# Quarters 1 and 3 of two cross attentions: exponentials taken per head from PSUM, and the constants of an opening moved

### Which function is being tuned?

```python
# both cross attentions, per head; q from the normed x, k and v from the 77 rows of the context
scores = (q @ k.T) * 8 ** -0.5              # 128 x 77
scores = scores + mask                      # L0_xattn only
p = softmax(scores, axis=-1)
x = x + (p @ v) @ Wo + bo
```

### Which lines change?

Quarters 1 and 3 of `L0_xattn` and of `L1_xattn` go into `SHIFTED`: for these eight quarters (two blocks, two streams) the subtraction on VectorE is gone, and four exponentials from PSUM stand in place of one from SBUF. In `L0_xattn` the negated maximum and the exponentials read the masked scores in the bank. The split of the router's pair constants into three bf16 parts (five small VectorE operations) goes from the opening of stream 0's `L0_xattn` to stream 1's `L0_xattn`, behind its norm, one operation to a step. The mean of the sampling constants (two VectorE operations) and the six GpSimd operations that make `onehot` go to the opening of `L1_ffn_weights`. `TURNS` and `HUMS` have new contents; stream 0's `HUMS` has 71 ones (67 before), stream 1's 29 (35 before).

```diff
-SHIFTED = {"L1_attn": (0, 1, 2, 3), "L2_attn": (0, 1, 2, 3)}
+SHIFTED = {"L1_attn": (0, 1, 2, 3), "L2_attn": (0, 1, 2, 3), "L1_xattn": (1, 3), "L0_xattn": (1, 3)}
...
-TURNS = [[0, 1, 1, 1, 3, 3, 1, 2, 3, 3, 1, 6, 1, 1, 4, 1, 1, 1, 1, 7, 4, 2, 1, 1, 1, 1, 1, 1, 2, 3, 4, 2, 2, 5, 2, 1, 1, 3, 1,
...
+TURNS = [[0, 2, 1, 4, 1, 1, 1, 1, 4, 2, 2, 6, 1, 2, 4, 2, 1, 2, 1, 5, 3, 1, 3, 5, 3, 1, 1, 1, 3, 5, 2, 2, 3, 5, 1, 1, 12, 1, 1,
...
-            "L0_xattn": Heads("L0_xattn", "L0x", SC, "cross", mask=True),
+            "L0_xattn": Heads("L0_xattn", "L0x", SC, "cross", mask=True, shifted=SHIFTED["L0_xattn"]),
...
-            "L1_xattn": Heads("L1_xattn", "L1x", SC, "cross"),
+            "L1_xattn": Heads("L1_xattn", "L1x", SC, "cross", shifted=SHIFTED["L1_xattn"]),
...
+        def split_pairs_dve(dve):
+
+            dve.wait_ge(pairs_raw_in, 16)
+            for k in range(PARTS):
+                if k:
+                    dve.wait_ge(pairs_split, 2 * k - 1)
+                    nc.vector.tensor_tensor(Sorted.raw[:, k, :], Sorted.raw[:, k - 1, :], Sorted.raw_bf[:, k - 1, :],
+                                            ALU.subtract).then_inc(pairs_split, 1)
+                    yield
+                    dve.wait_ge(pairs_split, 2 * k)
+                nc.vector.tensor_copy(Sorted.raw_bf[:, k, :], Sorted.raw[:, k, :]).then_inc(pairs_split, 1)
+                yield
...
+            if c.name == "L0_xattn" and z.i == 1:
+                yield from split_pairs_dve(dve)
...
-            if name == "L0_xattn":
-                if z.i == 0:
-
-                    dve.wait_ge(pairs_raw_in, 16)
-                    for k in range(PARTS):
...
-            if name == "L0_ffn" and z.i == 0:
+            if name == "L1_ffn_weights" and z.i == 0:
                 dve.wait_ge(setup_g, 10)
...
-            if name == "L0_xattn" and z.i == 0:
+            if name == "L1_ffn_weights" and z.i == 0:
                 pool.wait_ge(consts_in, 16)
```

More of the change, by code:

```diff
@@ L194 @@
 V_BIAS = ["L0x", "L1a", "L1x", "L2a"]
-TURNS = [[0, 1, 1, 1, 3, 3, 1, 2, 3, 3, 1, 6, 1, 1, 4, 1, 1, 1, 1, 7, 4, 2, 1, 1, 1, 1, 1, 1, 2, 3, 4, 2, 2, 5, 2, 1, 1, 3, 1,
[20 rows of a table removed]
-HUMS = ['0000001000010000000110111111110000000110111111111111000111000001100111011100010000101010000000000000000000000000000000000000001101011011111000000000000000001000000000000000001101100110001101000000000100001110010100000',
-        '01000000000010101000110001001100001100000100000000100100100000001000000011000000000000000000000000000000000000000000001100010000000010000000000000000000000100001000100110000010000100000000000001101101001']
+TURNS = [[0, 2, 1, 4, 1, 1, 1, 1, 4, 2, 2, 6, 1, 2, 4, 2, 1, 2, 1, 5, 3, 1, 3, 5, 3, 1, 1, 1, 3, 5, 2, 2, 3, 5, 1, 1, 12, 1, 1,
[19 rows of a table added]
+HUMS = ['0000000001110011000111111101011100010110111011111011000111010001011011111100100001000111100000000000000000000000000000000000101010010011011000000000010000100000001000010100000111000010000110000000100000011000000100000',
+        '00010100000000110000110000000001000000000010000011001000010000001101000010100000000000000000000000000000000000000000011000100000000000000000000000000000000000000000000101000110010000000000000000011110000']
 HUM_START = 8
```

### Where does the old version spend its time?

One profiled execution on the slowest core, in us unless ns is written; L12 is line 12 of the kernel. 1 busy time (PEld: TensorE's weight loads), 2 busy tenths in 40 slices (PEclk: granted clock), 3 DMA queues, 4 the chain that ended last, 5 costly groups with the idle time before them and its releaser, 6 DMA issues.

```text
span 225.6 us, 5339 instructions; the slowest of 8 cores (224.9 to 225.6 us)
## 1 busy us (share of the span) xinstructions
PE 213.4 (95%) x2037; PEld 158.9 (70%) x2037; DVE 141.4 (63%) x475; ACT 120.9 (54%) x342; POOL 40.3 (18%) x93
## 2 busy tenths in 40 slices
PE   7999989989999998999999999999999999999995
PEld 3456547748999864575788655567987876769994
DVE  5267699682791078448844555997697247576564
ACT  2554478233320119996955436996479563554431
POOL 4044610110000030022013231003344220110000
PEclk9999999999999999999999999999999999999999
DMA  6999979980000049100000000000000000000000
GB/s 112 282 336 327 346 199 282 313 302 3 0 3 1 3 161 323 77 0 4 0 3 1 3 0 1 0 3 3 0 3 0 3 1 1 3 0 0 3 0 23
DMA packets 4614, 17.64 MB, mean 78 GB/s; under 512 B 1259, under 2 KB 2155, under 8 KB 3822
## 3 DMA queue, kind: packets, MB, share of 16 engines
q1 hardware_dynamic: 4590, 17.31, 24.6%
HBM read 17.13 MB, written 0.13 MB: 76 GB/s over the span
## 4 chain that ended last, share of the span: by engine, by line
PE 52%; issue 19%; DVE 15%; ACT 6%; DMA 3%; POOL 2%; SPq 1%; POOLq 0%
PE ps L611 7%; PE ps L603 6%; PE ps L1338 3%; PE ps L1357 3%; PE ps L1358 3%; PE ps L492 3%; DMA small<-in_small 3%; PE ps L569 2%; ACT p L669 2%; DVE smx L707 2%; POOL rstd L473 2%; DVE p L1892 2%; PE ps L1514 2%; PE ps L504 2%; PE ps L1518 2%
## 5 line engine op out<-in xcount | busy, mean ns | idle before, releaser
L473 POOL TENSOR_TENSOR rstd<-mv,neghalf 128x1 f32<-128x1 f32 x34 | 18.7, 551 | 131.4 <-DVE mv L469 127.9
L492 PE MATMUL ps<-zeros_bf 128*128 128x512 bf16 x102 | 30.7, 384 | 0.0
L603 PE MATMUL ps<-consts,p 128*128 128x128 f32 (+1 forms) x128 | 19.9, 283 | 1.8 <-ACT p L669 1.0
L603 PEld LDWEIGHTS ps<-consts,p 128*128 128x128 f32 (+1 forms) x128 | 13.9, 144 | 8.4 <-ACT p L669 3.6
L685 ACT COPY pT<-ps 77x512 f32<-77x512 f32 (+1 forms) x32 | 18.8, 638 | 1.0 <-PE ps L603 1.0
L669 ACT ACTIVATE p<-ps,smx 128x128 f32<-128x128 f32 x64 | 18.9, 456 | 0.2 <-DVE smx L707 0.2
L707 DVE TENSOR_REDUCE smx<-ps 128x4 f32<-128x308 f32 (+1 forms) x32 | 17.9, 575 | 1.5 <-PE ps L569 1.0
L721 DVE RECIPROCAL on<-ps 128x128 f32<-128x128 f32 x10 | 9.5, 954 | 11.9 <-PE ps L611 11.9
L1057 PE MATMUL ps<-p,w_all 128*128 (+1 forms) x128 | 16.4, 277 | 0.0
L611 PE MATMUL ps<-pT,spread 128*32 128x128 f32 (+1 forms) x320 | 16.2, 279 | 0.0
L1057 PEld LDWEIGHTS ps<-p,w_all 128*128 128x128 f32 x128 | 15.2, 192 | 0.6 <-DVE p L1274 0.2
(11 more groups left out here) (360 smaller groups left out, 474.3 us busy)
## 6 DMA issues: line engine op xcount, KB each, us to landing
w_all<-in_w SPq DMA_DIRECT2D x4, 1536.0 KB, 16.6
w_all<-in_w SPq DMA_DIRECT2D x1, 3076.0 KB, 12.4
w_all<-in_w SPq DMA_DIRECT2D x1, 2048.0 KB, 15.3
w_all<-in_w SPq DMA_DIRECT2D x5, 256.0 KB, 9.9
w_all<-in_w SPq DMA_DIRECT2D x1, 768.0 KB, 9.7
w_all<-in_w SPq DMA_DIRECT2D x1, 512.0 KB, 6.3
wide_bias<-in_wide_bias SPq DMA_DIRECT2D x1, 384.0 KB, 7.5
wt<-in_qw SPq DMA_DIRECT2D x1, 384.0 KB, 4.7
```

The lines of the kernel that those rows point to most:

```text
L473: nc.gpsimd.tensor_tensor(z.rstd, z.mv[:, 1:2], neghalf[:, :], ALU.pow).then_inc(z.sem["rstd"], 1)
L492: nc.tensor.matmul(z.bank[bank][:, a:512], zeros_bf[:, 0:128], zeros_bf[:, a:512], start=True, stop=True)
L603: ins = nc.tensor.transpose(z.bank[t][0:c.nk, j * S:(j + 1) * S], z.p[:, t, j * c.nk:(j + 1) * c.nk], ident)
```

### How long did it take before?

| | |
|---|---|
| time, median of 3 runs | 227.64 us (227.4 to 227.72) |
| the profiled execution's own time | 227.64 us |
| its span on the slowest core | 225.6 us |
| TensorE matmul busy | 213.4 us (95%) |
| VectorE busy | 141.4 us (63%) |
| ScalarE busy | 120.9 us (54%) |
| GpSimd busy | 40.3 us (18%) |
| granted TensorE clock | 1.00 in every slice |

### Faster or slower?

New time over old: 0.9976, so close to no change.

The changed kernel takes 227.03 us (median of 17 runs, 226.48 to 228.9) where the kernel before took 227.70 us (17 runs beside them). The medians differ by 0.67 us, 0.29%. The ratio worked out over the runs is 0.9976, with a 95% interval of 0.9966 to 0.9986, so the kernel is faster by 0.24%, a small gain that is clear of the noise. The forecast was 226.6 us.

A forecast was written before the change was run, and what follows sets the result against it. The prediction took VectorE to bound L0_xattn. From 227.6 us, 1.2 us won in L0_xattn, 0.4 us lost in L1_xattn and 0.2 us won by moved constants gave 226.6 us, range 225.4 to 228.3 us.

The forecast's parts named there:

- VectorE bounds L0_xattn, and each stream's exponential waits for it: L0_xattn, 27.7 to 38.1 us: VectorE almost never idle, ScalarE's exponential waits for the subtraction; four fewer subtractions take off 1.9 us.
- the forecast 1.2 us: L0_xattn: the gain expected with the ScalarE queue counted, after 1.5 us at best.
- Four exponentials of 128x77 take 1.35 us: Shifted quarters: four exponentials from PSUM cost what four key copies took, adding 0.9 us of ScalarE each, 3.6 us per block.
- ScalarE was to become nearly full: End of L0_xattn: ScalarE, busy for 6.34 of 11 us before, becomes nearly full but holds.
- L1_xattn loses 0.4 us through ScalarE: L1_xattn: subtractions gate little, and 3.6 us more on ScalarE can delay copies of transposed scores; 0.4 us lost.
- The moved constants give 0.2 us: Constants moved to L1_ffn_weights leave a serial stretch for one where TensorE is full; about 0.2 us won.
- The new order of steps changes nothing: Whole kernel: not stated in the prediction; its sum has no term for the new order of steps.
- The time follows the typical core: Whole kernel: not stated in the prediction; its sum has no term for the slowest core.

### Why was the prediction right in its direction and wrong in its size?

The main cause of the outcome: in L0_xattn VectorE bounded both streams, and the change freed it in two ways, by 1.9 us of subtractions (worth 0.96 us of the block: with those quarters alone put back the kernel took 228.45 us, not 227.03) and by moving 1.1 us of constants to where VectorE was mostly idle (worth 1.2 us there: with the constants alone put back it took 229.01 us). About two thirds of that was given back by the new order of steps and of the matmuls of zeros: 1.1 us on a typical core, and 0.3 us in which the slowest core fell further behind. With the old code under the new order the kernel took 229.39 us, against 227.70 us before. What remained of the gain was 0.67 us. This split starts from the new order. Of the 1.1 us, 0.8 us stand in L0_xattn with the old code in it, and since the new code was not run under the old order there, that part may belong to the pair of code and order. The loss of 0.8 to 0.9 us in L2_attn and L2_xattn does not depend on it: the changed kernel took 225.83 us with the old order from L2_attn on.

**VectorE bounds L0_xattn, and each stream's exponential waits for it.** Right: from the first mask to the first reciprocal it was 10.74 us with the subtractions put back and 9.28 us without them. The sum took 1.2 us for the subtractions, and the block gained 0.96 us by them. Of the 1.46 us between the two, 0.5 us were lost behind the reciprocal, where the last quarter's exponentials, copies and matmuls on ScalarE and TensorE are left. The whole block became 1.30 us shorter, from 17.55 to 16.25 us, which is near the forecast 1.2 us by luck: it is 0.96 us for the subtractions and 1.20 us for the constants, less 0.84 us for the order.

**Four exponentials of 128x77 take 1.35 us.** Wrong size: 0.96 us. The key copies that served as the measure read a scale and a bias per partition and took 418 ns each; the exponentials read only a bias and took 344 ns. The extra load on ScalarE is 0.5 us a quarter, not 0.9. ScalarE was to become nearly full at the end of L0_xattn, and was busy for 7.60 of 11 us.

**L1_xattn loses 0.4 us through ScalarE.** Right sign, too large: 0.09 us. ScalarE was busy for 12.05 of 17 us without the block's change and for 13.48 us with it, and TensorE, busy for 16.7 us, set the pace either way. The change to this block is of no use.

**The moved constants give 0.2 us.** This term failed. The prediction saw that the pair split (five VectorE operations on the router's constants) left a place where it held back a norm, but it put no term for it in the sum and named the streams the wrong way round: stream 1 leads, and the split stood ahead of trailing stream 0's norm and, in the kernel before, of the leading stream's first mask (at 27.7 us, now 25.95 us). Only the constants that went to L1_ffn_weights got a price; that was 0.1 us, and the split's was 1.2 us. With all of them put back the five operations stood between the leading stream's first mask and its first maximum, and GpSimd, whose six operations came back too, was idle again before the next norm needed it.

**The new order of steps changes nothing.** Not said, but the sum put it at nothing without a reason, and this is the step that failed by most together with the constants. From the end of L0_attn_ff on, the block ahead of L0_xattn, the order by itself costs 1.11 us (old code, new order, against the kernel before). It shortens L0_ffn and L1_attn by 0.3 and 0.4 us, lengthens L0_xattn by 0.8 us as long as the old code stands in it, and L2_attn and L2_xattn together by 0.8 us in any case: with the order of the kernel before from L2_attn on, the changed kernel took 225.83 us.

**The time follows the typical core.** Not said either. The median core won 0.95 us, close to the 1.04 us forecast, but the slowest core fell 0.3 us further behind it, because GpSimd now did 3.6 us of other work, most of it constants that wait for a load of uneven landing time, ahead of a value on the critical path. With GpSimd's first eleven steps in the old order the kernel took 226.66 us, and the slowest core was 0.35 us above the median one, as before.

So the nearness of 1.04 and 0.95 us for the typical core is partly luck: the constants gave 1.1 us more than the sum had, and the order, which it left out, cost 1.1 us.

### What carries over to other kernels?

When a diff replaces a whole schedule (the fixed order of steps on the engines) along with a small piece of code, give the schedule a term of its own: compare the two block by block, at the same milestone of the same stream, and look most closely at blocks whose code did not change. Here that comparison showed 0.85 us lost in L2_attn and L2_xattn, and splicing in the old tail of the order turned a 0.24% gain into 0.9%.

Small work on constants is worth as much as the hot loop when it stands in the queue of the engine that bounds a stage: ask of each such piece what waits behind it in the same queue, and, where it waits for a load, what it does on the core whose load comes last.

For the price of an instruction, take a row with the same kinds of operands, not only the same shape.

### What did the runs show of the hardware?

- With the moved constants put back, a TensorE idle piece of 1.70 us in L0_xattn was followed on core 7 by a stretch at half the clock (0.50 granted, 1.2 GHz), which made the block 1.1 us longer there. Cores 1 and 2 of the same execution have the same mean clock, 0.992. On core 3 of the kernel after it was an idle piece of 1.51 us that ended at 16.07 us, followed by 0.50 between 18 and 20 us and 0.73 between 20 and 22 us; its L0_attn_ff ended at 28.55 us where core 7's ended at 26.03. That idle piece was the end of a wait for GpSimd. The load that GpSimd's constants wait for had landed on core 3 at 11.48 us, the latest of the eight, and `rstd` was made at 15.06 us though its input was ready at 13.49 us. TensorE was idle at this place for 0.51 to 1.51 us on the four cores with a late load, and on the four others it had no such idle piece.

```profile
15.06 0.57 POOL L472 TENSOR_TENSOR rstd<-mv,neghalf 128x1 f32<-128x1 f32 x1
...
16.07 0.33 PE L503 MATMUL ps<-consts,xm 128*128 128x128 f32 x1 [1.51 <-DVE xm L476]
```

- Not every core with such gaps shows a fall. Core 6 of the kernel after was idle for 1.36 us at that place, and its mean clock is 1.000. And with the constants put back, core 0 was idle on TensorE for 1.71 of the 4 us from 26 us, and its clock stayed at 1.00 in that stretch and the next.
- The same load of 204.5 KB (`small`), issued at the same place of the program, let GpSimd start at 8.9 us on one core of the kernel after and at 11.5 us on another of the same execution. The cause of that spread wasn't tried.
- The blocks are repeatable to hundredths: in the seven kernels that share the order of L1_ffn it took 19.49 us in six and 19.50 us in one.
